# A gated feed-forward kernel: the first body block by block over eight banks, later down products in one run of 32

**Trace summary.** How to read it: one execution, slowest core, us unless ns; L and a number is a source line. 1 busy time by engine, 2 the same in 40 slices (tenths; PEclk the granted TensorE clock), 3 DMA queues, 4 the chain that set the end, 5 groups by cost and what they waited for, 6 DMA issues and landing times.

```text
span 220.7 us, 4295 instructions
## 1 busy us (share of the span) xinstructions
PE 212.5 (96%) x1058; PEld 169.2 (77%) x1058; DVE 182.3 (83%) x402; ACT 143.4 (65%) x205; POOL 31.6 (14%) x149
## 2 busy tenths in 40 slices
PE   6889988999999999999999999999999999999995
PEld 3668756788888887888878888788788878878883
DVE  1479779979899898979889797988979798897785
ACT  3278799766864685567855586665855596655531
POOL 1165025000410013000410014000320005000000
PEclk9999999999999999999999999999999999999999
DMA  5995138344494459454665439453594535444533
GB/s 151 285 338 188 49 65 254 89 103 101 114 280 117 101 126 285 90 142 93 219 167 140 95 81 290 95 134 87 130 276 105 123 57 134 92 119 94 135 48 144
DMA packets 74842, 31.65 MB, mean 143 GB/s; under 512 B 64528, under 2 KB 65360, under 8 KB 74704
## 3 DMA queue, kind: packets, MB, share of 16 engines
q1 hardware_dynamic: 74688, 31.28, 53.3%
q10 hardware_dynamic: 144, 0.26, 0.5%
HBM read 19.47 MB, written 12.06 MB: 143 GB/s over the span
## 4 chain that ended last, share of the span: by engine, by line
PE 79%; DVE 6%; ACT 4%; issue 3%; DMA 3%; POOL 2%; SPq 1%; POOLq 0%; ACTq 0%; DVEq 0%
PE gate_ps L395 33%; PE val_ps L395 33%; PE y_ps L421 12%; DMA x_sb<-x_rows 3%; DVE h L665 2%; ACT h_round L531 2%; DVE absmax L674 1%; ACT h_int L540 1%; DVE h_blocks L723 1%; ACT gelu L523 1%; DVE down_round L745 1%; POOL newton L309 1%; POOL newton L311 0%; SPq L271 0%; ACT square L512 0%
## 5 line engine op out<-in xcount | busy, mean ns | idle before, releaser
L523 ACT ACTIVATE gelu<-gate_ps,rs 128x512 f32<-128x512 f32 x62 | 41.5, 674 | 50.0 <-PE gate_ps L395 47.0
L395 PE MATMUL val_ps<-up_hi,xs_hi 128*128 128x512 f32 (+1 forms) x120 | 49.2, 410 | 0.6 <-DVE h L665 0.6
L395 PE MATMUL gate_ps<-up_hi,xs_hi 128*128 128x512 f32 x120 | 47.0, 392 | 1.6 <-DVE xs_lo L638 0.9
L395 PE MATMUL val_ps<-up_hi,xs_lo 128*128 128x512 f32 (+1 forms) x120 | 46.8, 390 | 0.0
L395 PE MATMUL val_ps<-up_lo,xs_hi 128*128 128x512 f32 (+1 forms) x120 | 46.8, 390 | 0.0
L395 PE MATMUL gate_ps<-up_lo,xs_hi 128*128 128x512 f32 x120 | 46.7, 389 | 0.0
L395 PE MATMUL gate_ps<-up_hi,xs_lo 128*128 128x512 f32 x120 | 46.7, 389 | 0.0
L665 DVE TENSOR_TENSOR h<-val_ps,gelu 128x512 f32<-128x512 f32 x61 | 41.3, 677 | 5.6 <-PE val_ps L395 4.6
L531 ACT ACTIVATE h_round<-h,round_bias,quant 128x1024 f32<-128x1024 f32 x30 | 37.4, 1246 | 10.8 <-DVE quant L709 10.0
L723 DVE STREAM_TRANSPOSE h_blocks<-h_int 128x512 int32<-128x512 int32 x30 | 32.8, 1094 | 12.7 <-ACT h_int L540 12.7
L540 ACT ACTIVATE h_int<-h_round 128x1024 bf16<-128x1024 f32 x30 | 40.8, 1361 | 1.0
(11 more groups left out here) (112 smaller groups left out, 189.3 us busy)
## 6 DMA issues: line engine op xcount, KB each, us to landing
block_rows<-h_blocks SPq DMA_DIRECT2D x30, 256.0 KB, 2.0
h_q<-block_rows SPq DMA_DIRECT2D x120, 64.0 KB, 2.7
y_rows<-x_sb SPq DMA_DIRECT2D x15, 256.0 KB, 2.1
x_sb<-x_rows SPq DMA_DIRECT2D x7, 512.0 KB, 4.1
xt_sb<-x_cols SPq DMA_DIRECT2D x7, 512.0 KB, 4.9
up_sb<-up_t SPq DMA_DIRECT2D x3, 512.0 KB, 7.5
down_sb<-down_t SPq DMA_DIRECT2D x1, 1024.0 KB, 9.3
x_sb<-x_rows SPq DMA_DIRECT2D x2, 256.0 KB, 6.9
```

The lines of the kernel that those rows point to most:

```text
L395: mm = nc.tensor.matmul(out[:, 0:columns.stop - columns.start], x_part, up_part[:, n, k, columns], start=(m == 0), stop=(m == len(every) - 1))
L523: nc.scalar.activation(gelu[:, c, :], gate[:, :], ACT.Gelu, scale=rs[:, j:j + 1]).then_inc(gelu_ready, 1)
```

**Old kernel.**

| what | us |
|---|---|
| time, median of 3 (lowest, highest) | 221.23 (221.16, 221.58) |
| the profiled execution: its time, its span | 222.48, 220.7 |
| TensorE matmul busy, VectorE busy, ScalarE busy in the span | 212.5, 182.3, 143.4 |
| TensorE without a matmul, 0 to 5 / 10 to 45 / 212 to 220.7 us | 1.72 / 3.81 / 2.70 |
| TensorE without a matmul, 45 to 212 us | 0.00 |
| VectorE busy in 0 to 15 / 15 to 60 us | 5.96 / 39.33 |
| VectorE busy in a 25.6 us stretch of the middle | 22.19 |
| first real matmul begins; second batch of x has landed | 5.47; 12.3 |

**Computes.**

```python
scale = cond @ norm_w.T + 1.0
ms = jnp.mean(x * x, axis=-1, keepdims=True)
h = x * (scale[:, None, :] * jax.lax.rsqrt(ms + EPS))
u = h @ up_w.T
val, gate = jnp.split(u, 2, axis=-1)
h = val * jax.nn.gelu(gate, approximate=False)
hq = h + stop_gradient(act_quant(h) - h)            # per-token scale, 127 levels
wq = down_w + stop_gradient(weight_quant(down_w) - down_w)   # ternary, one scale
y = hq @ wq.T
return y + x
```

**Change tried.** From the third body on, the four down products of a body stand together in its third tile, ahead of the tile's last val block, and write four banks (in the last body the fourth comes after the body). The first body runs each up block for all four tiles, tile after tile, over four pairs of banks; the second body goes over three of these pairs in turn. The orders of the loads, of ScalarE and of VectorE follow; the first reciprocal root moves from GpSimd to VectorE, the rounding factors have a column for each tile, and a body's dequantisation factors are made in one instruction. The warm-up matmuls ahead of the work are 4 long and 8 short ones instead of 6 long ones. In the diff, `...` stands where lines are left out.

```diff
-        first_ps = [[gate_ps[0], val_ps[0], gate_ps[1], val_ps[1]], [setup_ps, spare_ps, y_ps[0], y_ps[1]]]
+        pairs = [(gate_ps[0], val_ps[0]), (gate_ps[1], val_ps[1]), (setup_ps, spare_ps), (y_ps[0], y_ps[1])]
+        SECOND_PAIRS = [(0, 1), (2, 0), (1, 2), (0, 1)]
+        SECOND_FREED = [(5, 6), (7, 9), (10, 11), (12, 13)]
...
+        run_y = [y_ps[0], y_ps[1], setup_ps, spare_ps]
+        ends_y = [y_ps[0], y_ps[1], val_ps[0], val_ps[1]]
 
         def y_of(i, j):
-            return ends_y[i, j] if isinstance(i, int) and (i, j) in ends_y else y_ps[j % 2]
+
+            if static(i) == 0:
+                return y_ps[j % 2]
+            return ends_y[j] if static(i) == last_body else run_y[j]
...
+            sp.dma_start(xt_sb[:, 0, 1, 0:TOK], x_cols[0, :, 1, 0:TOK]).then_inc(xt_first_loaded[1], 16)
             sp.dma_start(up_sb[:, 0, 1, :], up_t[:, 0, 1, :]).then_inc(up_first_loaded[1], 16)
-            sp.dma_start(x_sb[:, 0, :, :], x_rows[0]).then_inc(x_first_loaded, 16)
+            sp.dma_start(xt_sb[:, 0, :, TOK:body_tokens], x_cols[0, :, :, TOK:body_tokens]).then_inc(xt_loaded, 16)
             sp.dma_start(up_sb[:, 1, :, :], up_t[:, 1, :, :]).then_inc(up_loaded[0], 16)
+            sp.dma_start(x_sb[:, 0:ROWS, :, :], x_rows[0:ROWS].rearrange("b p j d -> p b j d")).then_inc(x_loaded, 16)
             sp.dma_start(up_sb[:, 2, :, :], up_t[:, 2, :, :]).then_inc(up_loaded[1], 16)
-            sp.dma_start(x_sb[:, 1, :, :], x_rows[1]).then_inc(x_loaded, 16)
             sp.dma_start(up_sb[:, 3, :, :], up_t[:, 3, :, :]).then_inc(up_loaded[2], 16)
-            sp.dma_start(xt_sb[:, 0, :, TOK:body_tokens], x_cols[0, :, :, TOK:body_tokens]).then_inc(xt_loaded, 16)
+            load_rows(1)
             sp.dma_start(down_sb[:, :, :], down_t).then_inc(down_loaded, 16)
-            load_body(1)
-            body(0, True, True, False)
-            with sp.Fori(1, bodies - 2) as i:
+            load_columns(1)
...
+                for k in range(K):
+                    pe.wait_ge(xs_hi_ready, k + 1)
+                    pe.wait_ge(up_hi_ready, k + 1)
+                    sums((0, 1), 0, k, xs_hi, up_hi, k == 0, False)
+                    pe.wait_ge(xs_first_ready, k + 1)
+                    sums((0, 1), 0, k, xs_lo, up_hi, False, False)
+                    pe.wait_ge(up_lo_ready, k + 1)
+                    sums((0, 1), 0, k, xs_hi, up_lo, False, k == K - 1)
+                pe.wait_ge(xs_ready, 1)
+                sums_of((2,), 0)
+                sums_of((3,), 0)
+                pe.wait_ge(scale_ready, K)
+                for j in range(TILES):
+                    sums_of((j,), 1)
+                for j in range(TILES):
+                    pe.wait_ge(gelu_ready, freed(0, j, 1))
+                    sums_of((j,), 2)
+                    pe.wait_ge(h_ready, freed(0, j, 1))
+                    sums_of((j,), 3)
+                    if j == 2:
+
+                        pe.wait_ge(down_sum_ready, 1)
+                        nc.tensor.matmul(gate_ps[0][:, 0:1], ones[:, :], down_sum[:, :], start=True, stop=True)\
+                            .then_inc(down_sum_ps_ready, 1)
...
                     elif second and j >= 1:
                         if j == 1:
                             pe.wait_ge(down_q_ready, 1)
+                            pe.wait_ge(h_ready, HALVES * TILES)
                         for n in range(j - 1, j if j < TILES - 1 else TILES):
-                            down_product(i - 1, n, n >= 2)
-                    elif not first and not second:
-                        down_product(i - 1, j, True)
+                            down_product(i - 1, n, n - 1 if n >= 2 else None)
+                    elif not second and j == RUN_TILE:
+                        for n in range(TILES - 1 if last else TILES):
+                            down_product(i - 1, n, (i - 1) * TILES if n == 0 else None)
...
+            def first_body():
+                gelu_half(0, 0, 0)
+                gelu_half(0, 1, 0)
+                high_parts(3)
+                gelu_half(0, 2, 0)
+                gelu_half(0, 3, 0)
+                gelu_half(0, 0, 1)
+                next_squares(0)
+                gelu_half(0, 1, 1)
+
+                act.wait_ge(down_loaded, 16)
+                nc.scalar.activation(down_round[:, :, :], down_sb[:, :, :], ACT.Abs,
+                                     accum_out=down_sum[:, :]).then_inc(down_sum_ready, 1)
+                gelu_half(0, 2, 1)
+                rounded(0, 0, False)
+                gelu_half(0, 3, 1)
+
+                act.wait_ge(down_scale_ready, 1)
+                nc.scalar.activation(down_round[:, :, :], down_sb[:, :, :], ACT.Identity,
+                                     scale=down_scale[:, :], bias=round_bias[:, :])\
+                    .then_inc(down_round_ready, 1)
+
...
+            high_parts(0)
+            high_parts(1)
+            act.wait_ge(x_loaded, 16)
+            for j in range(TILES):
+                sum_of_squares(0, j)
+            high_parts(2)
...
+            def first_rsqrt():
...
+            def first_body():
+                h_half(0, 0, 0)
+                low_parts(3)
+                for j in range(1, TILES):
+                    h_half(0, j, 0)
+                h_half(0, 0, 1)
+                row_factors(0, 0)
+                h_half(0, 1, 1)
+                row_factors(0, 1)
+                down_weights_scale()
+                scaled_parts(1, 0, True)
+                h_half(0, 2, 1)
+                row_factors(0, 2)
+                turn_blocks(0, 0, False)
+                h_half(0, 3, 1)
+                row_factors(0, 3)
+
+                dve.wait_ge(down_round_ready, 1)
+                nc.vector.tensor_scalar(down_round[:, :, :], down_round[:, :, :], ROUND + 1.0, ROUND - 1.0,
+                                        ALU.min, ALU.max).then_inc(down_clip_ready, 1)
+                row_results(dequant)
+
+            def second_body():
+                h_half(1, 0, 0)
+                turn_blocks(0, 1, False)
+                scaled_parts(1, 1, True)
+                h_half(1, 0, 1)
+                row_factors(1, 0)
+                turn_blocks(0, 2, True)
+                h_half(1, 1, 0)
+                turn_blocks(0, 3, True)
+                h_half(1, 1, 1)
+                row_factors(1, 1)
+                result(0, 0)
+                h_half(1, 2, 0)
+                scaled_parts(2, 0, True)
+                turn_blocks(1, 0, True)
+                h_half(1, 2, 1)
+                row_factors(1, 2)
+                turn_blocks(1, 1, True)
+                result(0, 1)
+                h_half(1, 3, 0)
+                h_half(1, 3, 1)
+                row_factors(1, 3)
+                turn_blocks(1, 2, True)
+                result(0, 2)
+                result(0, 3)
...
+            def body(i, last):
                 for j in range(TILES):
...
-                    if j == 0 and not first:
+                    h_half(i, j, 0)
+                    if j == 0:
+                        row_results(dequant)
                         scaled_parts(i, 1, True)
-                    if j == per_batch and not first and not last:
+                    if j == TILES - 1:
+                        result(i - 1, 2)
+                        if not last:
+                            result(i - 1, 3)
+                    if j == per_batch and not last:
                         scaled_parts(i + 1, 0, True)
                     if last and j == TILES - 1:
 
...
                     else:
-                        h_half(i, j, 1, first)
+                        h_half(i, j, 1)
                     row_factors(i, j)
...
-                    elif second and j:
-                        result(i - 1, j - 1)
-                        dve.wait_ge(y_done, j)
-                        row_results(j - 1, j - 1)
-                        if j == TILES - 1:
-                            result(i - 1, j)
-                    elif not first and not second:
-                        result(i - 1, j)
+                    else:
+                        turn_blocks(*before(i, j), True)
+                        if j == RUN_TILE:
+                            result(i - 1, 0)
+                            result(i - 1, 1)
 
...
+            for k in range(K):
+                first_scaled_parts(k)
+                dve.wait_ge(up_hi_ready, k + 1)
+                nc.vector.tensor_tensor(up_lo[:, 0, k, :], up_sb[:, 0, k, :], up_hi[:, 0, k, :].bitcast(F32),
+                                        ALU.subtract).then_inc(up_lo_ready, 1)
             dve.wait_ge(xt_loaded, 16)
             scaled_parts(0, 1, False)
-            body(0, True, False)
-            body(1, False, False, True)
+            low_parts(1)
+            first_rsqrt()
+            low_parts(2)
+            first_body()
+            second_body()
```

(203 more changed lines are left out.)

167 lines of the change are left out of this document (63 added, 104 removed).

**Forecast.** TensorE's own work was taken to bound the kernel from 45 us on, with VectorE nearly full before; 221.2 us less 0.85 (last six bodies) and 0.3 (front) gave 220.1 us, range 218.3 to 222.0.

**Effect.** The edit cost 2.0% of the run time.

The changed kernel took 225.94 us (median of 4, 225.04 to 226.70) against 221.41 us for the kernel before on the same chip: a ratio of 1.020, 95% interval 1.015 to 1.025. It is slower by 4.5 us.

The account below looks back on a forecast made before the run.

Parts of the forecast that it names:

- A body gains 0.15 us by one run: Steady bodies: one run of 32 down matmuls takes 3.50 us instead of 3.56 and three slow blocks go; 0.15 us a body.
- The wait for the second weights goes: Front: TensorE has all four tiles' first blocks to do while the second weights arrive, so their 1.6 us wait should go.
- the forecast waits near 20 us, at the sum of the down weights and at the bank: Front: TensorE loses about 1 us near 20 us, 2 us at the down weights' sum, 3 us at the bank.
- The third body begins at about 60.4 us, because VectorE's chain frees a bank at 58: Front: nearly full VectorE frees the first body's last product's bank at about 58 us; third body 60.4 against 60.7, 0.3 gained.
- VectorE's work of a body still fits, its results come into the run's shadow: Steady bodies: VectorE's halves lag one block behind and its results fall under the long run; no loss was forecast.
- The end is as before: End of the kernel: no change in time was forecast there.

**Why the prediction was wrong.**

The prediction was 220.1 us, faster; measured were 225.94 us, slower by 4.5. The main cause: the runs of 32 cost time in the third body, where the new first two bodies make their rows late, and in the last body, far more than the 0.14 us they save in each body between. With the runs left only in the fourth to the seventh body the kernel took 221.28 us against 222.12 for the kernel before beside it (ratio 0.994); with all of them, 225.94 against 221.41 (1.020); with the last body alone put back by tile, 224.66 against 221.57 (1.013). So the last body's run cost about 1.3 us and the third body's about 3.9; the third body alone was not put back, and two traces show only 1.5 and 2.9 us of waiting there, so part of its 3.9 us is not traced. The step that failed is that the prediction asked of the long run only whether VectorE keeps up with it, and had no term for the time at which each product's rows come back from DRAM.

1. *A body gains 0.15 us by one run.* Right: 25.30 us instead of 25.44.

2. *The wait for the second weights goes.* Right. It went further: x landed by 11.1 us, not 12.3, the first gelu began at 15.22 us, not 17.3, and TensorE did not wait once between 5.7 and 53.8 us. The first down product stood at 40.1 us instead of 44.7 (43.0 in the trace of the runs of 32 with the old first two bodies). None of the forecast waits near 20 us, at the sum of the down weights and at the bank came.

3. *The third body begins at about 60.4 us, because VectorE's chain frees a bank at 58.* The number was right (60.04 us) by luck, the reason wrong. VectorE freed that bank at 54.24 us. TensorE waited 2.58 us for the gathered rows. The queue of SyncE handles a tile in 5 to 6.4 us, because it issues a store, waits for the landing, and issues four gathers (2.5 us of issuing) before the next store. In the old first body the turns of the four tiles began 5.7, 7.1 and 5.8 us apart, which the queue could follow; block by block they began at 31.62 us instead of 23.95 and then 5.6, 4.3 and 2.3 us apart. The fourth tile's rows were turned by 44.9 us, no sooner than before (43.7), and stored only at 49.64. So the 3 to 4.6 us that TensorE was ahead were handed back there: 2.58 by the wait, and 1.34 by the lower clock behind it (point 6). That is why the new first two bodies alone, without the runs, were worth little (221.4 us against 221.57). With the first body's stores on GpSimd's queue, the wait before the fourth product was gone and 220.48 us were measured against 222.12, but a wait of 1.86 us for the second tile's store, issued among the loads of x, came in its place. So the queue's order sets the wait before the fourth product; that it is the only bound is not shown. The Trainium skill, "DMA: Bandwidth & Descriptors", section "Anatomy of one DMA — SWDGE (gpsimd) path", puts a fixed cost of about 2.0 us, mostly the confirmation that the data have landed, on a transfer issued by GpSimd, and adds a term for its bytes: for 256 KB an estimate of 2.6 us. This store is issued by SyncE, and the trace has somewhat less, 2.2 us from its issue at 38.36 us to the first gather at 40.58; the measurement counts.

4. *VectorE's work of a body still fits, its results come into the run's shadow.* In the fourth to the seventh body it did. The step failed as a test of the run, because it looked at VectorE alone. One run in a body's third tile asks for the fourth tile's rows one tile sooner than before. In the third body they were not back: 1.46 us of waiting, and 2.94 us in the trace with the last body put back by tile, with a granted clock of 0.87 in the 5 us behind it. The queue was still working off the first two bodies: the second body's fourth tile was turned by 70.01 us, but its store stood behind the gathers of the tile before until 71.61. With the old first two bodies the runs met no such wait there (the store went at 68.35 us). So the two parts together lost 4.5 us, where the runs alone lost 1.9 (223.45 against 221.57) and the new first two bodies alone nothing (221.4).

5. *The end is as before.* Failed, and it is the larger part of the loss in the profile, though not in the medians above: from the last tile's transposes to the last product 8.44 us instead of 6.05. The second tile of the last body is turned behind a tile's row factors and behind the run, at 209.35 us instead of 205.43. So its rows come back at 217.5 us, and TensorE waits 0.98 us; before that it waits 1.20 us for a bank which the run's third product holds until a result is added. The runs of 32 put into the kernel before alone showed the same two waits (1.21 and 0.94 us, 8.40 us in all), and the new first two bodies alone neither.

6. The prediction had no term for the clock. After the wait of 2.58 us the matmuls began 0.57, 0.43 and 0.38 us apart instead of 0.23, and the granted clock was 0.66 from 55 to 60 us and 0.50 from 57 to 59, so TensorE stood at 1.2 GHz for part of it. The Trainium skill, "TensorE: Matmul & The Clock Gate", section "HAM oscillation — how this bites in real kernels", describes matmuls at half speed after a wait for a transfer; here the trace agrees. The eight down matmuls and the val block behind that wait took 3.61 us; the same work at 46.44 us took 2.27. All four executions of the changed kernel had a mean clock of 0.992, those of the kernel before in the two sets 0.999 or 1.000.

In the profile the sum is: third body's start 0.5 us earlier, fourth body's 1.0 later (chain of waits, 87.15 us for 86.15), four bodies of -0.14 and a shorter run in the last, so +0.35 at the last transposes, and +2.4 at the end: 2.7 us. The other 1.8 us of the medians' difference lie in executions of which there is no trace.

**What to carry to other kernels.**

Before grouping products into one run, find for each of them the time at which its input arrives, and check the group's earliest consumer against its latest input, above all in the first body that uses the group and in the last, where no work follows that hides it. A faster engine ahead of a chain of store, landing and gather gains only what that chain can follow: cost the queue's own order a tile, beside the engines' busy shares, and compare it with the spacing at which the tiles will now arrive.

**What the runs showed of the hardware.**

The clock was not a function of the wait's length alone: behind waits of 2.58 us (the changed kernel) and 2.36 us (the changed kernel with two loads of x issued earlier) the stretch's granted clock was 0.66, while traces with waits of 2.77 us and 3.37 us (the new first two bodies alone; runs of 32 only in the fourth to the seventh body) kept 1.00. With the new first two bodies alone, four executions with a mean clock of 1.000 took 219.91 to 220.37 us, and six with 0.991 or 0.992 took 221.35 to 221.81: about 1.5 us between the two groups. It is not the only spread: the kernel before, at 0.999 or 1.000 throughout, took 221.26 to 222.91 us in 24 executions.

A store of 256 KB took 2.2 us from its issue to the first gather when two loads of 512 KB each were issued behind it on the same queue (38.36 to 40.58), and 5.0 us when GpSimd's queue issued it between the same two loads (38.35 to 43.36).
